# Trainium2: who loads the ids and issues the W0 gathers, and the order of the matmuls around them

## The edit

The 96 ids go to one SBUF row by a transfer of their own, the first on SP's queue. SP, ACT and POOL each wait for it, load registers from it and issue gathers; for groups 0 and 1 the eight of each are shared among the three, for 2 and 3 SP issues 5 and POOL 3. The first half of x moves to SP's queue, the layer-2 matrices and the common low-rank weights to ACT's, the small constants come first on ACT's. ACT copies x0's first half out of PSUM and DVE the second, where it was the other way round. On TensorE, bias and common products stand ahead of the first layer0, and turn_x0(1) after both attention products. All 32 copies of layer-2 matrices are POOL's. On DVE, building the attention mask precedes make_x1(0).

```diff
     CAT, TYPE, EXPERT = (slice(n * B, n * B + B) for n in range(3))
-    PG = 3
-    SG = GB - PG
-    AW = GB + 4
+    SP_B = [(0, 3), (10, 13), (16, 21), (24, 29)]
+    ACT_B = [(5, 8), (8, 10), (0, 0), (0, 0)]
+    POOL_B = [(3, 5), (13, 16), (21, 24), (29, 32)]
...
         ids_f = sb("ids_f", [P, 3 * B])
+        ids_row = sb("ids_row", [1, 3 * B], I32)
...
-        def gather_w0(eng, regs, b_first, landed):
-            for k, reg in enumerate(regs):
-                cat = eng.snap(reg, min_val=0, max_val=NCAT - 1)
-                eng.dma_start(w0_sb[:, b_first + k, :], W0[bass.ds(cat, 1), :, :].rearrange("o d h -> (o d) h"))\
+        def gather_w0(eng, regs, first, span, landed):
+            for b in range(*span):
+                cat = eng.snap(regs[b - first], min_val=0, max_val=NCAT - 1)
+                eng.dma_start(w0_sb[:, b, :], W0[bass.ds(cat, 1), :, :].rearrange("o d h -> (o d) h"))\
                    .then_inc(landed, 16)
...
@@ -228,18 +231,19 @@
         @block.sync
         def _(sp):
-            regs = [sp.alloc_register(f"sp_cat{k}") for k in range(GB + SG)]
-            sp.load(regs, ids[0:1, 0:GB + SG])
-            for g in range(NG):
-                if g == 2:
-                    sp.wait_ge(ids_in, 16)
-                if g >= 2:
-                    sp.load(regs[GB * (g % 2):GB * (g % 2) + SG], ids_sb[0:1, GB * g:GB * g + SG])
-                gather_w0(sp, regs[GB * (g % 2):GB * (g % 2) + SG], GB * g, w0_in[g])
-                if g == 1:
-                    sp.dma_start(common_sb[:, :], common).then_inc(common_in, 16)
-                    sp.dma_start(w2_t[:, :, :], W2_t).then_inc(w2_in, 16)
-                    sp.dma_start(wi_side_sb[:, :], wi_side).then_inc(wi_in, 16)
+            sp.dma_start(ids_row[:, :], ids).then_inc(row_in, 16)
+            sp.dma_start(x0[:, 0:HT, :], x_tok[:, 0:HT, :]).then_inc(x_in[0], 16)
+            regs = [sp.alloc_register(f"sp_cat{k}") for k in range(SP_B[1][1])]
+            sp.wait_ge(row_in, 16)
+            sp.load(regs, ids_row[0:1, 0:SP_B[1][1]])
+            for g in range(2):
+                gather_w0(sp, regs, 0, SP_B[g], w0_in[g])
+            sp.dma_start(wi_side_sb[:, :], wi_side).then_inc(wi_in, 16)
+            for g in range(2, NG):
+                first, last = SP_B[g]
+                sp.load(regs[0:last - first], ids_row[0:1, first:last])
+                gather_w0(sp, regs, first, SP_B[g], w0_in[g])
             sp.dma_start(wo_side_sb[:, :], wo_side).then_inc(wo_in, 16)
             for g in range(NG):
                 sp.wait_ge(out_ready, g + 1)
...
@@ -249,22 +253,19 @@
         @block.gpsimd
         def _(pool):
-            regs = [[pool.alloc_register(f"pool_cat{g}_{k}") for k in range(PG)] for g in range(2)]
-            pool.load(regs[0], ids[0:1, SG:GB])
-            gather_w0(pool, regs[0], SG, w0_in_pool[0])
-            pool.wait_ge(ids_in, 16)
-            for g in range(1, NG):
-                pool.load(regs[g % 2], ids_sb[0:1, GB * g + SG:GB * g + GB])
-                gather_w0(pool, regs[g % 2], GB * g + SG, w0_in_pool[g])
-            ex_regs = [[pool.alloc_register(f"pool_ex{i}_{k}") for k in range(n)]
-                       for i, n in enumerate((GB, 2 * GB - AW))]
+            regs = [pool.alloc_register(f"pool_cat{k}") for k in range(3)]
+            pool.wait_ge(row_in, 16)
+            for g in range(NG):
+                first, last = POOL_B[g]
+                pool.load(regs[0:last - first], ids_row[0:1, first:last])
+                gather_w0(pool, regs, first, POOL_B[g], w0_in_pool[g])
+            ex_regs = [pool.alloc_register(f"pool_ex{k}") for k in range(GB)]
             def select_w2(g):
-                regs = ex_regs[g == 1]
-                first = AW if g == 1 else GB * g
-                pool.load(regs, ids_sb[0:1, 2 * B + first:2 * B + GB * g + GB])
-                for k, reg in enumerate(regs, first):
+                first = GB * g
+                pool.load(ex_regs, ids_row[0:1, 2 * B + first:2 * B + first + GB])
+                for k, reg in enumerate(ex_regs, first):
                     e = pool.snap(reg, min_val=0, max_val=E - 1)
                     pool.tensor_copy(w2_sel[:, k, :], w2_t[:, bass.ds(e, 1), :].rearrange("p o n -> p (o n)"))\
                         .then_inc(w2_sel_pool, 1)
...
@@ -276,6 +277,7 @@
                     .then_inc(lo_ready[w], 1)
             pool.wait_ge(w2_in, 16)
+            select_w2(0)
             select_w2(1)
             weight_low("wi")
...
@@ -333,9 +335,11 @@
                 mm.then_inc(done, 1)
             def layer0(g):
-                pe.wait_ge(w0_in[g], 16 * SG)
-                pe.wait_ge(w0_in_pool[g], 16 * PG)
-                pe.wait_ge((x0_t_ready, x0_t_ready_act)[g // 2], 1)
+                for landed, (first, last) in ((w0_in[g], SP_B[g]), (w0_in_act[g], ACT_B[g]),
+                                              (w0_in_pool[g], POOL_B[g])):
+                    if last > first:
+                        pe.wait_ge(landed, 16 * (last - first))
+                pe.wait_ge((x0_t_ready_act, x0_t_ready)[g // 2], 1)
                 rows_times(x0_t, w0_sb, MIX0[g], g, l0_done)
             def turn_x1(g):
...
@@ -375,9 +379,7 @@
             def layer2(g):
                 pe.wait_ge(x2_t_ready, g + 1)
-                pe.wait_ge(w2_sel_act, AW if g else GB)
-                if g:
-                    pe.wait_ge(w2_sel_pool, GB * (g + 1) - AW)
+                pe.wait_ge(w2_sel_pool, GB * (g + 1))
                 rows_times(x2_t, w2_sel, MIX2[g], g, l2_done)
             def turn_x3(g):
...
@@ -482,41 +484,42 @@
             pe.wait_ge(first_in, 16)
             turn_x0(0)
             add_b0(0)
-            layer0(0)
             add_b0(1)
-            turn_x1(0)
-            add_b0(2)
-            attn_product(0)
-            keep_busy(2, bank[1])
-            layer0(1)
-            score_product(0)
-            pe.wait_ge(x0_t_ready, 1)
-            turn_x0(1)
-            turn_x1(1)
             pe.wait_ge(common_in, 16)
             common_wi(0)
             common_wi(1)
-            attn_product(1)
-            keep_busy(2, bank[0])
-            score_product(1)
-            pool_rows(0)
+            keep_busy(3, bank[1])
+            layer0(0)
+            add_b0(2)
+            layer0(1)
+            turn_x1(0)
             common_wi(2)
             common_wi(3)
-            keep_busy(2, bank[0])
+            attn_product(0)
+            turn_x1(1)
+            common_wo(0)
+            common_wo(1)
+            score_product(0)
+            attn_product(1)
+            pe.wait_ge(x0_t_ready_act, 1)
+            turn_x0(1)
+            score_product(1)
+            common_wo(2)
+            common_wo(3)
+            pool_rows(0)
+            pe.wait_ge(x0_t_ready, 1)
+            add_b0(3)
             turn_x2(0)
             pool_rows(1)
+            keep_busy(2, bank[1])
             add_b2(0)
             layer2(0)
             turn_x2(1)
             add_b2(1)
-            pe.wait_ge(x0_t_ready_act, 1)
-            add_b0(3)
             layer2(1)
             turn_x3(0)
-            common_wo(0)
-            common_wo(1)
+            layer0(2)
             turn_x3(1)
-            layer0(2)
             layer0(3)
             pe.wait_ge(hi_ready["small"], 1)
@@ -526,8 +529,6 @@
             pe.wait_ge(hi_ready["wi"], 1)
             pe.wait_ge(lo_ready["wi"], 1)
             hidden_dense(0, 0)
-            common_wo(2)
-            common_wo(3)
             pe.wait_ge(x3_ready, 2)
             attn_product(2)
             pe.wait_ge(x1_ready, 4)
...
-            def select_w2(first, last):
-                for k in range(first, last):
-                    e = act.snap(regs[k], min_val=0, max_val=E - 1)
-                    act.copy(w2_sel[:, k, :], w2_t[:, bass.ds(e, 1), :].rearrange("p o n -> p (o n)"))\
-                       .then_inc(w2_sel_act, 1)
             def copy_x0():
-                act.wait_ge(x0_turned, 2)
-                act.copy(x0_t[:, HT:NT, :].rearrange("p t n -> p (t n)"), bank[5][:, :]).then_inc(x0_t_ready_act, 1)
+                act.wait_ge(x0_turned, 1)
+                act.copy(x0_t[:, 0:HT, :].rearrange("p t n -> p (t n)"), bank[5][:, :]).then_inc(x0_t_ready_act, 1)
             def attn_tanh(g):
                 act.wait_ge(attn_in, g + 1)
@@ -646,28 +640,26 @@
                     act.wait_ge(mlp_done, 1 + (1 + k) * h)
                     act.copy(mlp_t[h][:, c], OUT[0][0][:, c] if h == 0 else OUT[1][k]).then_inc(mlp_copied, 1)
+            act.dma_start(first_sb[:, :], first).then_inc(first_in, 16)
             act.dma_start(ids_sb[:, :], ids.partition_broadcast(P)).then_inc(ids_in, 16)
-            act.dma_start(first_sb[:, :], first).then_inc(first_in, 16)
-            act.dma_start(x0[:, 0:HT, :], x_tok[:, 0:HT, :]).then_inc(x_in[0], 16)
+            act.dma_start(common_sb[:, :], common).then_inc(common_in, 16)
             act.wait_ge(warm_ready, 1)
```

(42 more changed lines are left out.)

## The computation

```python
x = x + einsum('bsd,bdh->bsh', x, W0[cat]) + b0[cat][:, None, :]
# layer 1, h = x
scores = einsum('bsa,a->bs', tanh(einsum('bsd,da->bsa', h, W1) + b1), v)
p = softmax(where(mask[type], scores[:, None, :], -1e30), -1)
x = h + einsum('bjl,bld->bjd', p, h) / count(mask)
x = x + einsum('bnh,boh->bno', x, W2[expert]) + b2[expert][:, None, :]
# layer 3: wi, wo plus 2 * (common_b @ common_a) plus 2 * (expert b @ expert a)
x = x + wo_(relu(wi_(x)))
```

## Baseline

| | |
|---|---|
| median of 3 runs | 67.36 us (67.36 to 75.77) |
| the profiled execution | 67.32 us, its span 64.4 us |
| PE busy | 54.3 us (84%) |
| DVE, ACT, POOL busy | 31.9, 22.5, 17.1 us |
| granted TensorE clock, 1.33 to 6.30 us | 1.00 |
| 6.30 to 11.31 us | 0.61 |
| 11.31 to 16.60 us | 0.50 |
| 16.60 to 27.70 us | 0.95 |
| 27.70 us to the end | 1.00 |
| what the DMA engines moved in the same five stretches | 126, 229, 304, 127, 16 GB/s |

### One profiled run, no edit

How to read it: one execution, slowest core, us unless ns; L and a number is a source line. 1 busy time by engine, 2 the same in 40 slices (tenths; PEclk the granted TensorE clock), 3 DMA queues, 4 the chain that set the end, 5 groups by cost and what they waited for, 6 DMA issues and landing times.

```text
span 64.4 us, 1377 instructions
## 1 busy us (share of the span) xinstructions
PE 54.3 (84%) x472; PEld 38.1 (59%) x474; DVE 31.9 (50%) x97; ACT 22.5 (35%) x61; POOL 17.1 (26%) x40
## 2 busy tenths in 40 slices
PE   1990700997999999999999999999999999999920
PEld 0320500765674766876645765867888888799700
DVE  1016910292086779484944837906644088408040
ACT  0530000012039895706956173221307280304400
POOL 1004874763320003895499200000000000000000
PEclk9999855555599999999999999999999999999999
DMA  0473598899978500000000000000000000500014
GB/s 0 39 254 95 161 300 250 218 300 368 342 204 207 226 10 0 5 20 0 0 0 0 0 0 10 0 0 0 0 0 0 0 0 0 163 0 0 0 38 125
DMA packets 6166, 5.37 MB, mean 83 GB/s; under 512 B 832, under 2 KB 5440, under 8 KB 6160
## 3 DMA queue, kind: packets, MB, share of 16 engines
q1 hardware_dynamic: 4432, 3.62, 18.4%
q10 hardware_dynamic: 1344, 0.89, 5.3%
q0 software_dynamic: 384, 0.79, 4.2%
HBM read 4.77 MB, written 0.52 MB: 82 GB/s over the span
## 4 chain that ended last, share of the span: by engine, by line
PE 76%; SPq 10%; DMA 5%; issue 2%; DVE 1%
PE bank L391 15%; PE bank L393 13%; PE bank L392 13%; PE bank L331 8%; SPq L232 7%; PE bank L293 6%; DMA w_sb<-W_dram 5%; PE bank L314 5%; PE bank L368 4%; SPq L222 2%; PE bank L299 2%; PE bank L469 2%; PE bank L475 2%; PE bank L349 2%; PE bank L358 1%
## 5 line engine op out<-in xcount | busy, mean ns | idle before, releaser
L598 ACT COPY x_t<-bank 128x256 f32<-128x256 f32 x8 | 3.0, 373 | 18.3 <-PE bank L293 18.2
L222 POOL DMA_DIRECT2D w_sb<-W_dram x12 | 6.9, 579 | 7.6 <-issue 7.3
L793 DVE SCALAR_TENSOR_TENSOR hid_lo<-bank,hid_hi 128x512 fp32r<-128x512 f32 x8 | 5.5, 687 | 4.0 <-ACT hid_hi L641 4.0
L299 PE MATMUL bank<-busy 128*128 128x512 bf16 x13 | 5.1, 521 | 1.8 <-DVE busy L810 1.3
L641 ACT ACTIVATE hid_hi<-bank 128x512 fp32r<-128x512 f32 x8 | 4.7, 596 | 4.8 <-PE bank L393 4.6
L331 PE MATMUL bank<-w_sb,x_t 128*32 128x128 f32 x64 | 3.2, 349 | 3.7 <-DMA w_sb<-W_dram 3.7
L269 POOL COPY w_sel<-w_t 128x128 f32 x20 | 4.9, 294 | 2.0 <-DMA w_t<-W_t_dram 2.0
L293 PE MATMUL bank<-first_sb,x 128*128 128x128 f32 x24 | 5.2, 298 | 0.0
L717 DVE TENSOR_TENSOR x<-bank,x 128x256 f32<-128x256 f32 x4 | 1.6, 422 | 6.9 <-PE bank L331 6.9
L331 PEld LDWEIGHTS bank<-w_sb,x_t 128*32 128x32 f32 x64 | 2.0, 134 | 5.0 <-DMA w_sb<-W_dram 3.9
L635 ACT CAST low_hi<-low 128x512 fp32r<-128x512 f32 (+1 forms) x5 | 2.6, 535 | 5.5 <-DVE low L779 5.5
(11 more groups left out here) (107 smaller groups left out, 115.1 us busy)
## 6 DMA issues: line engine op xcount, KB each, us to landing
w_sb<-W_dram SPq DMA_DIRECT2D x20, 64.0 KB, 2.8
w_sb<-W_dram POOLq DMA_DIRECT2D x12, 64.0 KB, 3.5
wi_side_sb<-wi_side_dram SPq DMA_DIRECT2D x1, 640.0 KB, 7.1
x<-x_dram ACTq DMA_DIRECT2D x2, 256.0 KB, 3.9
w_t<-W_t_dram SPq DMA_DIRECT2D x1, 512.0 KB, 5.3
wo_side_sb<-wo_side_dram SPq DMA_DIRECT2D x1, 512.0 KB, 4.6
out_dram<-out_sb SPq DMA_DIRECT2D x4, 128.0 KB, 1.9
first_sb<-first_dram ACTq DMA_DIRECT2D x1, 306.0 KB, 4.1
```

The lines of the kernel that those rows point to most:

```text
L222: eng.dma_start(w0_sb[:, b_first + k, :], W0[bass.ds(cat, 1), :, :].rearrange("o d h -> (o d) h"))\
L299: pe.matmul(b[:, :], busy[:, 0:P], busy[:, :], start=True, stop=True, skip_group_check=True)
L793: dve.scalar_tensor_tensor(out=hid_lo[c][:, :], in0=RING[(5 * h + c + 1) % 3][:, :], scalar=0.0, in1=hid_hi[c][:, :].bitcast(F32), op0=ALU ...
```

## Forecast, written ahead of the run

TensorE, nearly always busy from layer 0 onward, was taken to set the end; only the stretch before low_rank(0) at 27.74 us could shrink, by 4 to 5 us. 67.4 minus about 5 gave 62.4 us, range 60.6 to 64.9.

## Measured

The edit cost 7.2% of the run time.

The changed kernel takes 73.26 us (median of 10 runs, 71.49 to 75.36) against 67.58 us (66.54 to 76.01) for the kernel before beside it; ratio 1.0719, 95% interval 1.0564 to 1.0873: slower. The profiled execution of the changed kernel took 71.3 us, its span 68.3 us. That is faster than each of the ten, so the 2 us from there to the median are in no trace. A time also holds what lies outside the span, 1.6 to 2.0 us in some executions and 2.8 to 3.2 in others of the same kernel; where a step between two kernels is small, their median spans are given beside the times.

A forecast was written before the change was run, and what follows sets the result against it.

The forecast's parts named there:

- The start of layer 0: First layer0 on TensorE: about 9 us instead of 11.31, as ids land sooner and three queues share the gathers.
- The second layer0: Second layer0 on TensorE: at 11 us instead of 16.58, with b0 products, common products and dummies filling the wait.
- From the second layer0 to low_rank(0): TensorE stretch from layer0(1) to low_rank(0): 11.5 to 12 us at full clock against 11.2 before, low_rank(0) near 23 us.
- the forecast's bad case: Before low_rank(0): if the clock is still low until about 14 us, low_rank(0) starts near 24 us instead of 23.
- The way to the other side: TensorE waits at turn_x0(1) and layer2, 5 us with the low clock, giving 68 us; slower by over 2%: chance 0.03.
- The MLP: Behind low_rank(0): loses two common products, 0.35 us each, and otherwise stays.

## Looking back

### Why the prediction was wrong

The forecast was 62.4 us (60.6 to 64.9), faster; the kernel took 73.26.

**The start of layer 0: right.** The forecast put the first layer0 at about 9 us, from ids that land sooner and three issuers; it came at 8.81. The ids took 1.24 us to land, where 2 to 2.5 was allowed.

**The second layer0: too early by 2 us.** 11 us was forecast, 12.99 measured. The forecast counted when the gathers are issued and left out what is issued beside them: 512 KB of layer-2 matrices and 640 KB of wi_side went to the DMA engines at 6.3 and 6.6 us, and the last gather, issued at 6.77, took 5.97 us. With both held until those gathers had landed, and with them ten later gathers that SP issues behind wi_side, they landed by 10.6 us, and the kernel took 69.06 us. The Trainium skill, "DMA: Bandwidth & Descriptors", in "Issuing engines are not separate DMA queues", says that transfers of whichever issuer run on the same 16 DMA engines and interleave; this trace and that run agree.

**From the second layer0 to low_rank(0): the step that failed, and the main cause of the outcome.** The forecast allowed 11.5 to 12 us at full clock, because it was 11.2 us before. It measured 19.17 us. Two things filled it:

- *Half clock, nearly all of 4.6 us.* TensorE was busy 15.64 us there where it was 11.00. The granted clock was 0.50 from about 14.5 to 28.2 us, though the forecast's bad case was a clock that is low until about 14 us, priced at 1 us. With 14 dummy matmuls ahead of the second layer0, the 84 matmuls behind it took 5.49 us at full clock, where the changed kernel takes 7.95. The forecast took the dummies for fillers and gave their going out no price. The kernel before runs six of them between its first layer0 and turn_x2(0); the change took them out of there and has three ahead of the first layer0 and two behind pool_rows(1). With the transfers above held and the wait below moved, the same six put back brought 66.55 us down to 63.17, though they are nothing but extra work; 2.2 us of this lie in the span. The mean granted clock reads 0.99 to 1.00 in the four executions of 62.25 to 63.67 us and 0.91 to 0.95 in those without the six. The other two still took 68.35 and 70.26 us, and why the clock falls when it does stays open. The Trainium skill, "TensorE: Matmul & The Clock Gate", Part 1, has it that the low clock is the default and activity releases it; the direction agrees. The same page, in "Why this matters for your kernels", advises against idle gaps. Being without gaps was not enough here: with the two transfers held, TensorE was busy 9.15 of 9.15 us at a granted clock of 0.50.
- *Waits, 3.4 us of it, 2.42 in one piece.* The way to the other side that the forecast named was TensorE waiting at turn_x0(1) for x and at layer2 for GpSimd's copies. Neither shows in the trace of the changed kernel (with repairs made they came to 0.85 and 0.50 us). The wait was at add_b0(3), for VectorE's copy of x0, which stands in VectorE's program behind make_x2(0) and turn_probs(1), so that TensorE, VectorE and TensorE took turns. The forecast does not speak of VectorE's order at all. With the wait alone moved back behind add_b2(1), 0.73 us of waiting stayed there, for make_x2(0), and the kernel took 70.86 us; with the transfers held as well, 69.06 became 66.55.

**The MLP: right within 0.2 us.** Two common products less, 0.7 us, was the forecast; 0.52 us were won.

So the gain was real and was paid back: in the profiled executions 3.6 us were won up to the second layer0 and 8.0 lost behind it. The steps from the changed kernel, each median beside the last: the two transfers held, 73.26 to 69.06; the wait moved back, to 66.55; the dummies put back, to 63.17, 0.93 of the kernel before. The last time lies inside the forecast's range. In median spans, which leave out the 1.6 to 3.2 us that a time holds besides, the steps are 70.4, 67.2, 63.6 and 61.4 us; that is 3.5 below the kernel before (64.9), where the forecast had 5. The first step may not be the gathers' landing alone: one of its four executions, at 67.28 us, has a mean granted clock of 0.948, the other three 0.850 to 0.898, near the 0.900 in the profiled one of the changed kernel. How it splits was not measured.

### What to carry to other kernels

When a wait is moved on one engine and the work it waits for is moved on another, lay both programs side by side: the copy's place in VectorE's order, not its 0.69 us, made most of the wait of 2.42 us. A dummy matmul can be what keeps the clock up, though here it did so only in some executions; before removing one, price the following stretch at half speed (here 84 matmuls 7.95 us against 5.49). And a transfer that is issued earlier should be counted with everything else on the DMA engines while it flies.

### What the runs showed of the hardware that was not expected

TensorE can be busy without a gap and still stay at 1.2 GHz: 9.15 us of small fp32 products, biases and transposes at a granted clock of 0.50, in the run with the bulk transfers held. In that run the clock even fell, at about 8.4 us, while TensorE was busy 3.48 us of 3.48. What brings it back was not found. In several traces it rose shortly behind a pair of dummies: those at 26.53 us in the changed kernel (layer 2 at 0.64 us from 29.19), those at 24.03 with 14 dummies and the wait moved back, those at 26.61 with the six put back. But with the wait alone moved back, a pair just ahead of layer 2 (1.08 us at 27.49) did not bring it back, and it rose only near low_rank(0) at 34.83, with no more dummies; and with the transfers held and the wait moved back, the clock fell just ahead of a pair at 18.46 us and rose only at about 28.5, ten us later.

The granted clock in the rows is not always the clock. In the profile of the kernel with the six dummies put back it reads 1.00 throughout:

```profile
14.33:27.44 13.11, 13.11 (x109) 7.63 (x109) 5.89 (x26) 3.10 (x10) 3.88 (x16) 1.00 0.45 143
```

while 16 layer-0 matmuls take 1.08 us at 14.33 and layer 2's 16 take 0.65 at 27.76. The profile with the wait alone moved back reads 1.00 as well, with the second layer0 at 1.08 us. The durations tell the speed there. The Trainium skill, "TensorE: Matmul & The Clock Gate", Part 1, "Seeing it yourself", warns that these trace events have been unreliable; this run agrees.
